# One predicated copy over four heads in the attention scores of a vision tower

### Which function is being tuned?

```python
def _rel_shift(x):
    B, H, S, L = x.shape
    x = jnp.pad(x, ((0, 0), (0, 0), (0, 0), (1, 0)))
    x = x.reshape(B, H, L + 1, S)
    return x[:, :, 1:S + 1, :]
...
scores = (term1 + term3 + _rel_shift(term2 + term4)) / jnp.sqrt(jnp.asarray(dk, dtype=x.dtype))
attn = jax.nn.softmax(scores, axis=-1)
```

### Which lines change?

The two predicated copies of a half step, one for each bank of psS (two heads each), become one over both banks (four heads). The one copy waits for the scores of both banks, both reductions wait for the one copy, and the signal `chosen` counts two in a slot where it counted four. The matmuls' waits for it are renumbered.

```diff
-        s_ok, chosen, s_max = signal("s_in_psum", 6), signal("s_selected", 4), signal("row_max", 4)
+        s_ok, chosen, s_max = signal("s_in_psum", 6), signal("s_selected", 2), signal("row_max", 4)
...
-                        for b in range(2):
-                            own = psS[:, b, 0:PAIR].rearrange("p (h t) -> p h t", h=2)
-                            upper = psD[:, 2 * TILE * b:2 * TILE * (b + 1)].rearrange("p (h t) -> p h t", h=2)
-                            dve.wait_ge(s_ok.sem, s_ok.at(s1, 3 * c + b + 2))
-                            nc.vector.copy_predicated(own[:, :, c * TILE:(c + 1) * TILE],
-                                                      later[:].unsqueeze(1).broadcast_to([TILE, 2, TILE]),
-                                                      upper).then_inc(chosen.sem, 1)
+                        four = psS[:, :, 0:PAIR].rearrange("p b (h t) -> p b h t", h=2)
+                        upper = psD[:, 0:4 * TILE].rearrange("p (b h t) -> p b h t", b=2, h=2)
+                        dve.wait_ge(s_ok.sem, s_ok.at(s1, 3 * c + 3))
+                        nc.vector.copy_predicated(four[:, :, :, c * TILE:(c + 1) * TILE],
+                                                  later[:].unsqueeze(1).unsqueeze(1).broadcast_to([TILE, 2, 2, TILE]),
+                                                  upper).then_inc(chosen.sem, 1)
+                        dve.wait_ge(chosen.sem, chosen.at(s1, c + 1))
                         for b in range(2):
                             own = psS[:, b, 0:PAIR].rearrange("p (h t) -> p h t", h=2)[:, :, 0:S - 1 + c]
-                            dve.wait_ge(chosen.sem, chosen.at(s1, 2 * c + b + 1))
                             nc.vector.tensor_reduce(mx[g1][:, c, 4 * q1 + 2 * b:4 * q1 + 2 * b + 2], own,
                                                     AX.X, ALU.max).then_inc(s_max.sem, 1)
...
-                    pe.wait_ge(chosen.sem, chosen.at(s, 2) if c else chosen.at(s - 1))
+                    pe.wait_ge(chosen.sem, chosen.at(s, 1) if c else chosen.at(s - 1))
```

### Where does the old version spend its time?

The page is one execution under the profiler, slowest core; times in us unless marked ns, Lnnn a source line. Parts: engine busy times, 40 slices in busy tenths (PEclk is TensorE's granted clock), DMA queues, the critical chain, the costliest instruction groups (busy, mean ns, idle before and its releaser), DMA issues. The chain is left out here.

```text
span 3606.9 us, 87936 instructions
## 1 busy us (share of the span) xinstructions
PE 3154.7 (87%) x34081; PEld 2473.8 (69%) x34081; DVE 2583.2 (72%) x6003; ACT 1611.8 (45%) x3233; POOL 1584.8 (44%) x1965
## 2 busy tenths in 40 slices
PE   7889897499999999999995723999599999998997
PEld 6777776387878788887883211778377777775776
DVE  6878886578888888888884776544366666665987
ACT  5666665156656666666663311322133333332221
POOL 2555554266666666666661011577100000004776
PEclk9989998599999999999997855999799999998999
DMA  5666664655655656556555601454333333225776
GB/s 166 206 184 201 199 205 146 152 142 138 167 149 152 164 138 170 154 153 170 133 131 152 189 3 46 119 139 124 103 109 103 107 105 107 92 88 146 221 214 161
DMA packets 449385, 518.09 MB, mean 144 GB/s; under 512 B 64279, under 2 KB 418947, under 8 KB 448540
## 3 DMA queue, kind: packets, MB, share of 16 engines
q1 hardware_dynamic: 427520, 473.21, 46.4%
q0 software_dynamic: 21504, 39.94, 4.1%
HBM read 306.94 MB, written 215.94 MB: 145 GB/s over the span
## 5 line engine op out<-in xcount | busy, mean ns | idle before, releaser
L1305 POOL DMA_INDIRECT sb_ye<-scratch_ye,sb_table x224 | 242.8, 1084 | 805.9 <-DMA sb_gw<-scratch_gw 733.6
L878 DVE TENSOR_REDUCE p_mx<-p_psS 98x2 f32<-98x390 f32 (+1 forms) x1024 | 527.4, 557 | 0.0
L824 ACT ACTIVATE p_after<-p_psF 98x392 f32<-98x392 f32 x512 | 255.2, 498 | 483.3 <-PE p_psF L970 483.3
L827 ACT ACTIVATE p_probs<-p_psE 98x392 f32<-98x392 f32 x1024 | 450.1, 496 | 0.0
L872 DVE COPY_PREDICATED p_psS<-p_later,p_psD 98x196 f32<-98x196 uint32 x1024 | 330.5, 362 | 122.7 <-PE p_psS L956 114.2
L773 POOL TENSOR_SCALAR_AFFINE_SELECT p_after<-p_after 98x392 f32<-98x392 f32 x512 | 273.8, 535 | 243.0 <-ACT p_after L824 242.8
L1293 POOL DMA_INDIRECT scratch_xe<-sa_xs,sa_table x224 | 220.9, 986 | 207.3 <-DMA sa_xs<-scratch_xf 141.8
L777 POOL TENSOR_SCALAR_AFFINE_SELECT p_probs<-p_probs 98x392 f32<-98x392 f32 x512 | 273.9, 535 | 86.2 <-ACT p_probs L827 80.5
L993 PE MATMUL p_psO<-p_probs,p_v 98*32 98x196 f32 x4096 | 279.1, 344 | 2.0 <-POOL p_probs L777 1.9
L940 PE MATMUL p_psD<-p_K,p_U 96*98 96x98 bf16 (+1 forms) x2048 | 187.6, 215 | 37.9 <-DVE p_later L859 30.3
L940 PEld LDWEIGHTS p_psD<-p_K,p_U 96*98 96x98 bf16 x2048 | 159.7, 128 | 75.4 <-DVE p_later L859 30.4
(11 more groups left out here) (304 smaller groups left out, 10068.6 us busy)
## 6 DMA issues: line engine op xcount, KB each, us to landing
scratch_stack<-p_st SPq DMA_DIRECT2D x64, 784.0 KB, 6.1
p_L<-scratch_stack SPq DMA_DIRECT2D x192, 196.0 KB, 4.3
p_U<-scratch_stack SPq DMA_DIRECT2D x192, 196.0 KB, 4.5
scratch_xe<-p_zero SPq DMA_DIRECT2D x32, 1024.0 KB
ex_xin<-scratch_xe SPq DMA_DIRECT2D x56, 512.0 KB, 4.0
scratch_ye<-ex_y SPq DMA_DIRECT2D x56, 512.0 KB, 2.8
p_x<-in_x SPq DMA_DIRECT2D x16, 1344.0 KB, 10.9
p_x<-in_x SPq DMA_DIRECT2D x16, 1008.0 KB, 9.1
```

The lines of the kernel that those rows point to most:

```text
L824: act.activation(after[c][:].rearrange("p h t -> p (h t)"), psF[:, 0:4 * TILE], ACT.Exp, scale=DK ** -0.5).then_inc(p_ok.sem, 1)
L827: act.activation(probs[c][:, b, :], psE[:, b, 0:PAIR], ACT.Exp, scale=DK ** -0.5).then_inc(p_ok.sem, 1)
L878: nc.vector.tensor_reduce(mx[g1][:, c, 4 * q1 + 2 * b:4 * q1 + 2 * b + 2], own, AX.X, ALU.max).then_inc(s_max.sem, 1)
L1305: nc.gpsimd.indirect_dma_start(out=ye[v][u][:, t, k, :], out_offset=None, in_=d["ye"], in_offset=bass.IndirectOffsetOnAxis(ap=table[:, at ...
```

### How long did it take before?

| what | value |
|---|---|
| time, median of three runs | 3614.9 us |
| span of the profiled execution | 3606.9 us |
| PE, DVE, ACT, POOL busy in the span | 87%, 72%, 45%, 44% |
| PE busy from 1300 to 1900 us (attention) | 591.3 us of 600 |
| DVE busy from 1300 to 1900 us | 498.9 us of 600 |
| ACT, POOL busy from 1300 to 1900 us | 374.1 us, 396.4 us |
| granted clock of PE from 1300 to 1900 us | 1.00 |

### What was predicted before the run?

TensorE was taken as attention's bound, with VectorE leading around the max chain; 0.2 us once plus 0.08 us in three half steps, about 0.4 us per image, gave 26 us over 64 images: 3641 us, range 3608 to 3665 us.

### Faster or slower?

The edit cost 0.75% of the run time.

The changed kernel takes 3640.0 us (median of 4 runs, 3637.4 to 3642.7 us) where the kernel before takes 3616.4 us in the same job: 1.0075 times as long, 95% interval 1.005 to 1.0099, 24 us more. The profiled executions span 3606.9 us before and 3635.7 us after.

The account below looks back on a forecast made before the run.

Parts of the forecast that it names:

- TensorE is the bound in attention and VectorE leads it in some places only: Attention, 1300 to 1900 us: TensorE busy 591.3 of 600 us, VectorE 498.9 us; VectorE leads some 9 us around the max chain.
- the one copy takes 0.57 us: Copy over four heads: 0.36 us for one copy plus about 0.2 us for 196 more columns, 0.57 us.
- the reductions start 0.61 us after it: First reduction waits until the four-head copy ends, about 0.04 us more: 0.61 us after the copy's start, 0.08 us later.
- 0.2 us for the second 196 columns: In the four-head copy, the 196 columns beyond those of one two-head copy add about 0.2 us.
- the copy's wait for both banks: Where VectorE had idled on TensorE, the copy starts about 0.2 us later, counted once per image around the max chain.
- three half steps carry 0.08 us each: Around the max chain, later reductions add 0.08 us in each of three half steps; with 0.2 us once, about 0.4 us.
- the stretch that the prediction looked at: Some 9 us of VectorE without idle time around the max chain, once per image, where delays add up and reach TensorE.
- the total is 26 us: About 0.4 us per image landing on TensorE, over 64 images: 26 us, 0.7% slower.
- The way to the other side: Faster copy: reductions 0.1 us earlier in three half steps, 64 times 0.3 us less, 3596 us; faster by over 0.5%: chance 0.08.

### Why the prediction came out in total, and which terms of it did not

The main cause of the outcome, 3616.4 to 3640.0 us, is the two new waits, not the new instruction. The one predicated copy waits for the scores of both banks, and the row-maximum reductions wait for a copy that ended just before them. In the half steps where VectorE leads, both push TensorE's next score matmuls: these stages grew by 0.64 us per image, of which 0.28 us were left in an image's period. With the two small copies kept and both waits put in, the kernel took 32 us more than before; with the first wait alone 9 us; with the second alone (0.13 us per half step, where the change makes 0.07 us) 17 to 21 us.

- That TensorE is the bound in attention and VectorE leads it in some places only, around the max chain above all: it held. A VectorE operation of 0.42 us added once per image behind the max chain cost 10 to 12 us; one of 0.54 us added in a half step with idle time behind it cost nothing (ratio 1.0001).
- That the one copy takes 0.57 us, and the reductions start 0.61 us after it, 0.08 us later than before: measured 0.567 us, 0.60 us and 0.07 us. This estimate took the fixed part of a copy once and its columns twice, and added the 0.04 us of a wait for the operation just ahead. Its 0.2 us for the second 196 columns had no row beside it; they measured 0.205 us.
- That the copy's wait for both banks costs 0.2 us once per image: in size near, in number wrong. The copy ahead of the max chain started 0.25 us later in every image. With this wait alone the stages grew by 0.33 us before anything is given back, in two half steps: 0.22 us behind the max chain and 0.10 us four half steps later.
- That three half steps carry 0.08 us each for the later reductions, and the sum is 0.4 us per image: for the stretch that the prediction looked at, the three half steps behind the max chain, the sum held (0.26, 0.07 and 0.06 us, 0.39 us). For the image it did not, in two terms that nearly cancel. A second stretch, where VectorE's work on psM comes ahead of the copies again, was missed: two more half steps grew by 0.18 and 0.07 us. And 0.32 us per image came back and was not in the sum. In the kernel before, the first transposed-score matmuls (psF) of every second image waited for the DMA of the image's maxima (1.32 us from the first psD to the first psF matmul, 0.57 us in the other image); after the change there is hardly such a wait (0.61 and 0.63 us). This wait stood in the page (31.9 us of idle time before L970, 13.7 us after).
- That the total is 26 us: measured 24 us, but this closeness is in part luck. 0.64 less 0.32 is 0.32 us; the period grew by 0.28 us, 18 us over 64 images in the profiled executions. The other 6 us are within the measured interval (18 to 36 us) and are not located.
- Why the maxima's wait shrank: TensorE did not come later to it, counted from the end of VectorE's copy of the maxima (the psD matmuls just ahead of the waiting ones start at 4.39 us before, 4.45 us after), but the transfer's last part landed sooner (5.65 and 4.78 us). The loads issued ahead of it had a longer head start, 3.81 us in place of 3.05 us. That the transfer waits behind these loads fits the traces; no run isolates it.
- A term that the prediction did not have: the first two operations of the max chain took 0.64 us in place of 0.76 us in the mean (see the last section), and so hid 0.12 us per image. The copy's 0.25 us, twice the 0.07 us of the reductions, less this 0.12 us, give 0.27 us, against 0.26 us measured in the half step that these delays reach.
- The way to the other side, one copy fast enough that the reductions start earlier: its copy would have had to end before 0.49 us; it ended at 0.57 us.

The Trainium skill, page "VectorE: DVE Perf Modes", section "The DRAIN you can't avoid", reports for eight chained tensor copies that a semaphore after each of them "costs nothing extra here", and its section "Rules for kernel authors" says to "Minimize op *count*, not sems". Taken as it stands, that rule speaks for the change, which has 512 operations fewer. This case's traces do not agree where the wait is for the operation just ahead: with the copies done in 0.62 us, a reduction that needs only the first of them starts at 0.53 us, 0.09 us before the second ends, and one that waits for the second starts at 0.66 us, 0.04 us after. That wait alone made the kernel 1.0048 times as long. The measurement decides.

### What carries over to other kernels?

Merging two operations of one engine saves a fixed part, 0.16 us here for each merged pair by the sum of durations (two of 0.362 us against 0.567 us). But it may take away two overlaps that were worth more here: the first of the two could start on the first half of its input, and the operation behind could start before the second had ended. Count from the start of the first to the start of the consumer (0.53 against 0.60 us), not by durations. And a delay on a leading engine isn't simply multiplied by the half steps: look over a whole period for each place where it arrives, and for waits of another kind (a transfer) that shrink with it. Look at alternate periods too, where the work repeats over two of them: a mean of 0.94 us hid 1.32 and 0.57 us here.

### What did the runs show of the hardware that had not been expected?

Small VectorE operations between SBUF tiles took from 0.18 to 0.45 us, and their ends went with what GpSimd did beside them. The timeline of VectorE before:

```profile
1211.06 0.33 DVE L885 TENSOR_TENSOR p_mf<-p_mx,p_cnext 98x32 f32<-98x32 f32 x1
1211.42 0.45 DVE L888 TENSOR_SCALAR p_nm<-p_mf 98x32 bf16<-98x32 f32 x1
1211.90 0.19 DVE L890 SCALAR_TENSOR_TENSOR p_nm<-p_mf,p_nm 98x32 bf16<-98x32 f32 x1
```

and of GpSimd before:

```profile
1210.81 0.54 POOL L773 TENSOR_SCALAR_AFFINE_SELECT p_after<-p_after 98x392 f32<-98x392 f32 x1
1211.29 0.54 POOL L777 TENSOR_SCALAR_AFFINE_SELECT p_probs<-p_probs 98x392 f32<-98x392 f32 x1
```

L885 ends at 1211.39 us and L888 at 1211.87 us, each within 0.04 us of the end of a GpSimd operation (1211.35 and 1211.83 us). In the changed kernel the chain has moved against GpSimd, and the two operations take 0.43 and 0.18 us:

```profile
1226.94 0.43 DVE L884 TENSOR_TENSOR p_mf<-p_mx,p_cnext 98x32 f32<-98x32 f32 x1
1227.40 0.18 DVE L887 TENSOR_SCALAR p_nm<-p_mf 98x32 bf16<-98x32 f32 x1
```

L884 ends at 1227.37 us, 0.05 us after GpSimd's L777 (1226.79 us, 0.53 us long), and L887, with GpSimd done, needs 0.18 us. By the sum of the two durations this chain is 0.17 us shorter after the change in this image (0.61 against 0.78 us). From the start of the first to the end of the second it takes 0.76 us before and 0.64 us after in the mean over the images. No run here isolates it. The Trainium skill, page "GPSIMD Engine Reference", section "Key points", states that GpSimd shares its SBUF interfaces with VectorE, with contention for VectorE operations with two SBUF inputs or in a mode that uses two ports. The traces agree in the pattern of these ends for L885, which has two SBUF inputs; L888 has one, and no row here tells its mode.
